# The order of two groups in the layer norms of an eight-layer kernel

## The chip, the cores and the metric

The kernel runs on one core of a Trainium2 chip. The metric is the time of one execution on the device, in microseconds (us); the median of several executions is compared. Engines are called by the profile's names: PE is TensorE (with PEld for its weight loads), DVE is VectorE, ACT is ScalarE, POOL is GpSimd, SP is SyncE. Each engine works through its own instruction stream in order, and the streams wait for each other, and for their own earlier instructions, at semaphores that the program places.

## The reference, cut to what matters

The input becomes a hidden state h of 8 batch entries x 164 tokens x 64 features. Eight layers follow (a Mamba block, three attentions and four mixtures of experts), each of the form

```python
h = h + layer(_layernorm(h, axis=-1))

def _layernorm(x, axis=-1, eps=1e-05):
    m = jnp.mean(x, axis=axis, keepdims=True)
    v = jnp.var(x, axis=axis, keepdims=True)
    return (x - m) / jnp.sqrt(v + eps)
```

Some layers normalize again inside: `ffn1` normalizes 16-wide heads twice, `ffn2` has two root mean square norms (no mean taken off), `ffn3` a second layer norm on the first one's result, and `mamba` two more norms.

## The kernel before

The batch is worked in two passes of four entries. In a pass the 4 x 164 tokens lie as tiles of 82 partitions (tokens) x 64 features, eight tiles in all, and the eight are two groups of four (`GROUPS = 2`, `U = 4`). One instruction on a group works on 82 x 256 numbers. Every layer is a function (`mamba`, `ffn0`, `attn1`, `ffn1`, `attn2`, `ffn2`, `attn3`, `ffn3`) that writes out each engine's instruction stream by hand, and all engines meet at a barrier between layers. Nothing of the next layer runs ahead of it.

A norm is made by `normalize` on DVE and `roots` on POOL. The document calls its steps by letters, with the group's number behind:

- R (L565): the sum over the features, `tensor_reduce`
- C (L568): the input less its mean, `scalar_tensor_tensor`
- S (L574): the squares, `tensor_tensor`
- Q (L577): the sum of the squares, `tensor_reduce`
- V (L580): variance plus eps, `tensor_scalar` on 82 x 4 numbers (82 x 16 for the heads of `ffn1`); it raises `var_ready`
- P (L595): on POOL, that to the power -0.5; it raises `rstd_ready`
- X (L583): the centred input times P's result, `tensor_tensor`; DVE waits for `rstd_ready` before it

Before the change DVE's order is R0 R1 C0 C1 S0 S1 Q0 Q1 V0 V1 X0 X1. A step of one group stands between two dependent steps of the other, and `wait_back(steps, dve, 1)` waits only for the instruction before the last one. The root mean square norm (`rms` in `ffn2`) has no R and C. In the single-group norms of `mamba` each step waits for the one just before it.

What takes the norm's result: in `mamba`, `ffn0`, `attn1`, `ffn1`, `attn2`, `attn3`, the second norm of `ffn3` and both `rms` calls of `ffn2`, X raises a semaphore per group and PE turns that group's tokens (L607, four transposes). In PE's stream both groups' transposes come first, and the first projection of group 0 only behind those of group 1:

```python
for g in range(GROUPS):
    pe.wait_ge(xn_ready, g + 1)
    turn_tokens(pe, w, g, tiles(w.xn, g)).then_inc(turned, 1)
for g in range(GROUPS):
    pe.wait_ge(xT_ready, g + 1)
    ...
```

`xT_ready` is raised by ACT, which copies the turned group from PSUM to `xT`; the projections of group g stand behind it.

In the other four uses of a pass (the first norms of `ffn2` and `ffn3`, and `heads_norm` twice in `ffn1`) DVE itself goes on with the result, behind X1. A pass thus has 13 norms of two groups, the kernel 26. POOL clears buffers at the start of some layers (`ffn1`, `attn2`, `ffn2`) before it comes to P0: its stream has these `memset`s first. In `ffn2` behind the second `rms`, DVE copies the turned tokens once more (L2315) and PE's router products (L2197) wait for that copy.

Of the kernel before, what the change touches and what calls it, by code (L numbers as in the profile page):

```python
# [12 lines left out]
ALU = mybir.AluOpType  # L13
ACT = mybir.ActivationFunctionType
X = mybir.AxisListType.X
# [43 lines left out]
def wide(ap, n):  # L59

    return ap.unsqueeze(2).broadcast_to([ap.shape[0], ap.shape[1], n])
# [490 lines left out]
def wait_back(steps, eng, back):  # L552

    eng.wait_ge(steps.sem, steps.n - back)


def normalize(dve, steps, groups, eps, var_ready, rstd_ready, base, centre=True, ready=None):

    back = len(groups) - 1
    f = groups[0][0].shape[2]
    if centre:
        for src, dst, squares, sums in groups:
            steps.did(dve.tensor_reduce(sums, src, X, ALU.add))  # L565
        for src, dst, squares, sums in groups:
            wait_back(steps, dve, back)
            steps.did(dve.scalar_tensor_tensor(out=dst, in0=wide(sums, f), scalar=1.0 / f, in1=src,  # L568
                                               op0=ALU.mult, op1=ALU.subtract, reverse1=True))
    for src, dst, squares, sums in groups:  # L570
        if centre:
            wait_back(steps, dve, back)
        x = dst if centre else src
        steps.did(dve.tensor_tensor(squares, x, x, ALU.mult))  # L574
    for src, dst, squares, sums in groups:
        wait_back(steps, dve, back)
        steps.did(dve.tensor_reduce(sums, squares, X, ALU.add))  # L577
    for i, (src, dst, squares, sums) in enumerate(groups):
        wait_back(steps, dve, back - i)
        dve.tensor_scalar(sums, sums, 1.0 / f, eps, ALU.mult, ALU.add).then_inc(var_ready, 1)  # L580
    for i, (src, dst, squares, sums) in enumerate(groups):
        dve.wait_ge(rstd_ready, base + i + 1)
        ins = dve.tensor_tensor(dst, dst if centre else src, wide(sums, f), ALU.mult)  # L583
        if ready is None:
            steps.did(ins)
        else:
            ins.then_inc(ready, 1)


def roots(pool, w, all_sums, var_ready, rstd_ready, base):  # L590
# [44 lines left out]
def mamba(nc, d, w):  # L635
# [3 lines left out]
    with ExitStack() as ctx:  # L639
# [241 lines left out]
        def _(dve):  # L881
            def one(src, dst, g):
                return [(tiles(src, g), tiles(dst, g), tiles(squares, g), sums[:, g * U:(g + 1) * U])]

            normalize(dve, v_step, per_group(w.h, w.xn, squares, sums), 1e-5, var_ready, rstd_ready, 0, ready=xn_ready)

            dve.wait_ge(zero_ready, 1)
# [123 lines left out]
            add_mix(1)  # L1011
            v_step.wait(dve)
            normalize(dve, v_step, one(w.xn, mix, 1), 1e-5, var_ready, rstd_ready, GROUPS + 1)
            gain(mix, w.m_ln1_g, 1)
            shift(mix, w.m_ln1_b, 1).then_inc(mixed, 1)
            for g in range(GROUPS):
                dve.wait_ge(ffn_ready, g + 1)
                dve.wait_ge(mixed, g + 1)
                v_step.did(dve.tensor_tensor(tiles(w.xn, g), tiles(mix, g), tiles(ffn, g), ALU.add))
                v_step.wait(dve)  # L1020
                normalize(dve, v_step, one(w.xn, w.xn, g), 1e-5, var_ready, rstd_ready, 2 * GROUPS + g)
                gain(w.xn, w.m_ln2_g, g)
                v_step.did(shift(w.xn, w.m_ln2_b, g))
                v_step.wait(dve)
                v_step.did(dve.tensor_tensor(tiles(w.h, g), tiles(w.h, g), tiles(w.xn, g), ALU.add))
# [1843 lines left out]
```

## Time and profile before

| | |
|---|---|
| median of 3 runs | 1553.88 us (1553.17 to 1557.0) |
| the profiled execution's own time | 1547.11 us |
| its span, first to last instruction | 1545.4 us |
| busy: PE, DVE, ACT, POOL | 971.0, 905.2, 533.1, 219.8 us |
| mean granted TensorE clock | 0.708 |

Busy time is the time in which an engine had an instruction running. No engine is busy for two thirds of the span: the kernel is a chain of short steps that pass from engine to engine. The clock is a share of TensorE's full 2.4 GHz.

### The profile page before, as it was taken

The numbers are of one execution on the slowest core, as the hardware profiler recorded it, in microseconds if no ns is written. First come the engines' busy times: TensorE is split into PE (matmuls) and PEld (weight loads), VectorE is DVE, ScalarE is ACT, GpSimd is POOL, SyncE is SP. The second block draws the span as 40 slices with busy tenths as digits, with TensorE's granted clock in tenths as the row PEclk, the third lists the DMA queues.
The fourth block names the chain that finished last, engine by engine and source line by source line (L and its number), as shares of the span: only waits on it lengthen the run. The fifth ranks groups of instructions, "written<-read, shape, count | busy, mean of one in ns | idle before, by whom it ended". The sixth has DMA issues, their size and how long they took to land. (4 is left out here: it accounts for less than half of the span.)

```text
span 1545.4 us, 18866 instructions
## 1 busy us (share of the span) xinstructions
PE 971.0 (63%) x6629; PEld 650.4 (42%) x6629; DVE 905.2 (59%) x2065; ACT 533.1 (34%) x1118; POOL 219.8 (14%) x268
## 2 busy tenths in 40 slices
PE   6447578677266766382665757867727676638266
PEld 3223436555234522162642333655523452216264
DVE  2458454475455557778445855447645555777844
ACT  0245112114040316858223521211304031685822
POOL 7025100102241000000102610010224100000010
PEclk9989587688586677555585968769758667755558
DMA  7200000000000000000000000000000000000000
GB/s 148 53 4 1 0 0 1 1 1 2 0 1 1 1 1 1 0 1 0 1 5 6 1 0 0 1 1 1 2 0 1 1 1 1 1 0 1 0 1 5
DMA packets 22696, 9.58 MB, mean 6 GB/s; under 512 B 20341, under 2 KB 22075, under 8 KB 22501
## 3 DMA queue, kind: packets, MB, share of 16 engines
q1 hardware_dynamic: 21060, 8.20, 2.8%
q8 instruction: 55, 0.90, 0.2%
q0 software_dynamic: 1536, 0.12, 0.1%
q14 instruction: 45, 0.36, 0.1%
HBM read 7.98 MB, written 0.34 MB: 5 GB/s over the span
## 5 line engine op out<-in xcount | busy, mean ns | idle before, releaser
L595 POOL TENSOR_TENSOR ffn_sums<-ffn_sums,neg_half 82x4 f32<-82x4 f32 (+1 forms) x36 | 50.8, 1425 | 544.7 <-DVE ffn_sums L580 544.7
L607 PE MATMUL banks<-ident,xn 82*64 82x82 f32 x112 | 21.1, 344 | 167.1 <-DVE xn L583 167.1
L2483 PE MATMUL banks<-ident,attn_frac 82*82 82x82 f32 x256 | 41.5, 343 | 107.4 <-DVE attn_frac L2734 83.1
L607 PEld LDWEIGHTS banks<-ident,xn 82*64 82x64 f32 x112 | 12.7, 159 | 174.0 <-DVE xn L583 174.0
L2483 PEld LDWEIGHTS banks<-ident,attn_frac 82*82 82x82 f32 x256 | 34.7, 190 | 111.5 <-DVE attn_frac L2734 84.5
L2500 PE MATMUL banks<-attn_vals,attn_aT 82*82 82x64 f32 x512 | 78.8, 347 | 0.0
L2500 PEld LDWEIGHTS banks<-attn_vals,attn_aT 82*82 82x82 f32 x512 | 74.3, 261 | 4.4 <-issue 2.5
L1784 ACT ACTIVATE ffn_probs<-banks 82x984 f32<-82x984 f32 x40 | 37.3, 982 | 99.5 <-PE banks L1665 99.5
L709 POOL TENSOR_TENSOR drive<-spread_b,dtx 128x328 f32<-128x328 f32 x64 | 57.3, 901 | 69.6 <-DVE dtx L933 35.6
L2588 ACT ACTIVATE attn_z<-attn_z,attn_peak 82x164 f32<-82x164 f32 x128 | 53.4, 419 | 29.5 <-DVE attn_peak L2699 29.5
L997 DVE TENSOR_TENSOR_SCAN state<-banks,drive 128x328 f32<-128x328 f32 x64 | 53.4, 834 | 14.4 <-issue 8.2
L1716 DVE TENSOR_REDUCE ffn_maxima<-banks 82x4 f32<-82x328 f32 x80 | 47.9, 660 | 14.0 <-PE banks L1684 14.0
L789 PE MATMUL banks<-prod,ident 128*128 128x328 f32 x128 | 52.8, 498 | 1.0 <-DVE prod L1005 1.0
L2512 PE MATMUL banks<-attn_kf,attn_qf 64*82 64x164 f32 x256 | 37.7, 432 | 20.0 <-DVE attn_z L2692 10.4
L1795 DVE SCALAR_TENSOR_TENSOR ffn_probs<-ffn_probs,causal 82x328 f32<-82x328 f32 x80 | 39.0, 537 | 18.7 <-ACT ffn_probs L1784 16.9
L1394 PE MATMUL banks<-attn_vals,attn_probs 82*82 82x65 f32 x256 | 48.3, 341 | 2.4 <-DVE attn_prod L1452 2.4
L1394 PEld LDWEIGHTS banks<-attn_vals,attn_probs 82*82 82x82 f32 x256 | 42.1, 254 | 3.4 <-issue 2.7
L2207 PE MATMUL banks<-ffn_x2T,f_w 64*128 64x328 f32 (+1 forms) x176 | 36.6, 561 | 8.6 <-DVE ffn_hh L2330 8.1
L2681 DVE TENSOR_SCALAR attn_low<-attn_low 82x656 f32<-82x656 f32 x32 | 15.9, 497 | 44.2 <-ACT attn_low L2571 44.2
L2512 PEld LDWEIGHTS banks<-attn_kf,attn_qf 64*82 64x82 f32 x256 | 24.5, 211 | 40.8 <-DVE attn_z L2692 16.9
L840 ACT ACTIVATE spread_b<-banks 128x328 f32<-128x328 f32 x64 | 28.3, 443 | 36.2 <-PE banks L740 36.0
L746 PE MATMUL banks<-bc_parts,sel_bc 96*128 96x328 bf16 x64 | 22.8, 357 | 25.9 <-DVE prod L1005 23.7
(546 smaller groups left out, 2657.7 us busy)
## 6 DMA issues: line engine op xcount, KB each, us to landing
n_sel_bc<-c_sel_bc_dram SPq DMA_DIRECT2D x1, 1536.0 KB, 10.1
image<-x_dram SPq DMA_DIRECT2D x18, 48.0 KB, 2.5
n_w<-L_ffn_w_dram SPq DMA_DIRECT2D x2, 320.0 KB
f_Wd<-L_ffn_Wd_dram SPq DMA_DIRECT2D x2, 256.0 KB
f_W<-L_ffn_W_dram SPq DMA_DIRECT2D x2, 256.0 KB
n_sel_expert<-c_sel_expert_dram SPq DMA_DIRECT2D x1, 510.0 KB, 11.6
n_w<-L_ffn_w_dram SPq DMA_DIRECT2D x1, 340.0 KB
out_dram<-h SPq DMA_DIRECT2D x2, 164.0 KB
```

The source lines that it names most:

```text
L595: pool.tensor_tensor(sums, sums, half, ALU.pow).then_inc(rstd_ready, 1)
L709: pool.tensor_tensor(drive[:, q % 3, :], spread_b[:, q % 3, :], dtx[:, g, :], ALU.mult).then_inc(drive_ready, 1)
L789: pe.matmul(ps[q // QG][:, 0:COLS], w.ident[:, :], prod[:, q % 3, :], start=(q % QG == 0), stop=(q % QG == QG - 1)).then_inc(y_sum, 1)
L997: dve.tensor_tensor_scan(state[:, q % 3, :], bank(DECAY_BANK, q), drive[:, q % 3, :], 0.0, ALU.mult, ALU.add).then_inc(scanned, 1)
L1394: last = pe.matmul(o, pr[:, t * TP:(t + 1) * TP], vals[:, 2 * b, hd, :], start=True, stop=(t == 0))
L1716: last = dve.tensor_reduce(out, both[:, :, :, (0, TP)[t]:(TP, W3)[t]], X, ALU.max)
L1784: act.activation(self.probs[:, i % 4, :, :], self.w.banks[0:TP, self.s_bank(i):self.s_bank(i) + 2, 0:2 * self.W3], ACT.Exp).then_inc(self. ...
L1795: last = dve.scalar_tensor_tensor(out=four[:, :, c, :], in0=four[:, :, c, :], scalar=2.0, in1=each(self.w.causal01[:, 0:TP], 4), op0=ALU.m ...
L2483: last = pe.transpose(ps[4 + par][0:TP, (2 * c + t) * TP:(2 * c + t + 1) * TP], frac[:, i, par, c, t * TP:(t + 1) * TP], w.ident[0:TP, 0:TP])
L2500: last = pe.matmul(o, aT[:, j % 2, par, (2 * c + t) * TP:(2 * c + t + 1) * TP], vals[:, 2 * (tile // 2) + t, hd * D:(hd + 1) * D], start=F ...
L2512: last = pe.matmul(ps[2 * (j % 2) + par][0:TP, c * SEQ:(c + 1) * SEQ], qf[rows, g, 2 * pair + c, at:at + TP], kf[rows, g, 2 * pair + c, ke ...
L2588: last = act.activation(head, head, ACT.Exp, scale=0.125, bias=peak[:, i, m:m + 1], accum_out=total[:, i, m:m + 1])
```

## The change

`normalize` writes the same instructions in another order. For one group nothing changes. For two groups DVE's order becomes R0 C0 S0 Q0 V0 R1 C1 S1 X0 Q1 V1 X1, and within a group each of R, C, S, Q and V waits for the instruction just before it. X0, the first group's scaling, stands behind S1, and Q1 behind it waits for S1 alone. In the root mean square norm the order becomes S0 Q0 V0 S1 X0 Q1 V1 X1 (before: S0 S1 Q0 Q1 V0 V1 X0 X1). Nothing is added or taken away on any engine; POOL, PE, ACT and SP keep their streams.

```diff
@@ def normalize(dve, steps, groups, eps, var_ready, rstd_ready, base, centre=True, ready=None):
-    back = len(groups) - 1
     f = groups[0][0].shape[2]
-    if centre:
-        for src, dst, squares, sums in groups:
-            steps.did(dve.tensor_reduce(sums, src, X, ALU.add))
-        for src, dst, squares, sums in groups:
-            wait_back(steps, dve, back)
-            steps.did(dve.scalar_tensor_tensor(out=dst, in0=wide(sums, f), scalar=1.0 / f, in1=src,
-                                               op0=ALU.mult, op1=ALU.subtract, reverse1=True))
-    for src, dst, squares, sums in groups:
-        if centre:
-            wait_back(steps, dve, back)
-        x = dst if centre else src
-        steps.did(dve.tensor_tensor(squares, x, x, ALU.mult))
-    for src, dst, squares, sums in groups:
-        wait_back(steps, dve, back)
-        steps.did(dve.tensor_reduce(sums, squares, X, ALU.add))
-    for i, (src, dst, squares, sums) in enumerate(groups):
-        wait_back(steps, dve, back - i)
-        dve.tensor_scalar(sums, sums, 1.0 / f, eps, ALU.mult, ALU.add).then_inc(var_ready, 1)
-    for i, (src, dst, squares, sums) in enumerate(groups):
+
+    def scale(i):
+        src, dst, squares, sums = groups[i]
         dve.wait_ge(rstd_ready, base + i + 1)
         ins = dve.tensor_tensor(dst, dst if centre else src, wide(sums, f), ALU.mult)
         if ready is None:
             steps.did(ins)
         else:
             ins.then_inc(ready, 1)
+
+    for i, (src, dst, squares, sums) in enumerate(groups):
+        if centre:
+            steps.did(dve.tensor_reduce(sums, src, X, ALU.add))
+            steps.wait(dve)
+            steps.did(dve.scalar_tensor_tensor(out=dst, in0=wide(sums, f), scalar=1.0 / f, in1=src,
+                                               op0=ALU.mult, op1=ALU.subtract, reverse1=True))
+            steps.wait(dve)
+        x = dst if centre else src
+        steps.did(dve.tensor_tensor(squares, x, x, ALU.mult))
+        if i:
+            scale(i - 1)
+        if i and ready is None:
+            wait_back(steps, dve, 1)
+        else:
+            steps.wait(dve)
+        steps.did(dve.tensor_reduce(sums, squares, X, ALU.add))
+        steps.wait(dve)
+        dve.tensor_scalar(sums, sums, 1.0 / f, eps, ALU.mult, ALU.add).then_inc(var_ready, 1)
+    scale(len(groups) - 1)
```

## Rows read from the trace of the kernel before

**Rows 1.** The profile's page: busy time by engine, and POOL's costliest group

```profile
PE 971.0 (63%) x6629; PEld 650.4 (42%) x6629; DVE 905.2 (59%) x2065; ACT 533.1 (34%) x1118; POOL 219.8 (14%) x268
...
L595 POOL TENSOR_TENSOR ffn_sums<-ffn_sums,neg_half 82x4 f32<-82x4 f32 (+1 forms) x36 | 50.8, 1425 | 544.7 <-DVE ffn_sums L580 544.7
```

**Rows 2.** Timeline, ffn0's norm: start us, length us, engine, line, count, idle before

```profile
185.15 0.74 DVE L565 TENSOR_REDUCE ffn_sums<-h 82x4 f32<-82x256 f32 x2 [1.79 <-PEq L2789]
...
187.81 0.28 DVE L580 TENSOR_SCALAR ffn_sums<-ffn_sums 82x4 f32<-82x4 f32 x2
188.04 1.98 POOL L595 TENSOR_TENSOR ffn_sums<-ffn_sums,neg_half 82x4 f32<-82x4 f32 x2 [6.50 <-DVE ffn_sums L580]
189.08 0.42 DVE L583 TENSOR_TENSOR xn<-xn,ffn_sums 82x256 f32<-82x256 f32 x1 [0.99 <-POOL ffn_sums L595]
...
190.05 0.42 DVE L583 TENSOR_TENSOR xn<-xn,ffn_sums 82x256 f32<-82x256 f32 x1 [0.55 <-POOL ffn_sums L595]
190.34 0.44 ACT L1143 ACTIVATE xT<-banks 64x328 f32<-64x328 f32 x1 [3.96 <-PE banks L607]
190.53 0.46 PEld L607 LDWEIGHTS banks<-ident,xn 82*64 82x64 f32 x4 [0.52 <-DVE xn L583]
...
190.95 0.55 PEld L1117 LDWEIGHTS banks<-xT,f_W 128*128 128x128 f32 x2
```

**Rows 3.** Timeline, a single-group norm of mamba: every step waits for the last

```profile
169.20 0.42 DVE L565 TENSOR_REDUCE sums<-xn 82x4 f32<-82x256 f32 x1
...
171.01 0.17 DVE L580 TENSOR_SCALAR sums<-sums 82x4 f32<-82x4 f32 x1
...
172.29 0.42 DVE L583 TENSOR_TENSOR xn<-xn,sums 82x256 f32<-82x256 f32 x1 [1.12 <-POOL sums L595]
```

**Rows 4.** Timeline, ffn2's first norm, POOL's last memset and the first rms

```profile
471.29 0.74 DVE L565 TENSOR_REDUCE ffn_sums<-h 82x4 f32<-82x256 f32 x2 [1.33 <-PEq L2789]
...
472.81 0.95 POOL L1643 MEMSET ffn_maxima<- 82x1024 f32 x1
...
476.27 0.42 DVE L583 TENSOR_TENSOR xn<-xn,ffn_sums 82x256 f32<-82x256 f32 x1 [0.56 <-POOL ffn_sums L595]
476.73 0.76 DVE L574 TENSOR_TENSOR ffn_squares<-xn 82x256 f32<-82x256 f32 x2
...
480.31 0.42 DVE L583 TENSOR_TENSOR ffn_rn<-xn,ffn_sums 82x256 f32<-82x256 f32 x1 [0.55 <-POOL ffn_sums L595]
```

**Rows 5.** Timeline, attn2's norm: POOL's memset and DVE's V pair

```profile
427.93 1.81 POOL L1500 MEMSET attn_dots<- 128x2048 f32 x1 [10.13 <-POOLq L2789]
...
430.62 0.28 DVE L580 TENSOR_SCALAR attn_sums<-attn_sums 82x4 f32<-82x4 f32 x2
```

**Rows 6.** Timeline, ffn1's first norm: POOL's last memset, the V pair, X0, X1

```profile
292.00 1.81 POOL L1643 MEMSET ffn_maxima<- 82x2048 f32 x1
...
292.78 1.05 DVE L580 TENSOR_SCALAR ffn_sums<-ffn_sums 82x4 f32<-82x4 f32 x2
...
295.02 0.42 DVE L583 TENSOR_TENSOR xn<-xn,ffn_sums 82x256 f32<-82x256 f32 x1 [1.18 <-POOL ffn_sums L595]
...
295.99 0.42 DVE L583 TENSOR_TENSOR xn<-xn,ffn_sums 82x256 f32<-82x256 f32 x1 [0.56 <-POOL ffn_sums L595]
```

**Rows 7.** Timeline, the first heads norm of ffn1: both P, X0, X1

```profile
392.69 5.76 POOL L595 TENSOR_TENSOR ffn_sums<-ffn_sums,neg_half 82x16 f32<-82x16 f32 x2 [19.04 <-DVE ffn_sums L580]
395.62 0.43 DVE L583 TENSOR_TENSOR ffn_f_n<-ffn_f_n,ffn_sums 82x256 f32<-82x256 f32 x1 [2.88 <-POOL ffn_sums L595]
398.49 0.42 DVE L583 TENSOR_TENSOR ffn_f_n<-ffn_f_n,ffn_sums 82x256 f32<-82x256 f32 x1 [2.44 <-POOL ffn_sums L595]
```

**Rows 8.** Timeline, behind ffn2's second rms: X1, the router's weight loads, DVE's copy

```profile
520.10 0.42 DVE L583 TENSOR_TENSOR ffn_rn<-xn,ffn_sums 82x256 f32<-82x256 f32 x1 [0.55 <-POOL ffn_sums L595]
...
521.47 2.31 PEld L2197 LDWEIGHTS banks<-f_routerT,ffn_x2T 128*82 128x82 f32 x16 [0.44 <-issue]
521.84 0.49 DVE L2315 COPY ffn_x2T<-banks 64x328 f32<-64x328 f32 x1 [0.48 <-ACT ffn_x2T L2257]
```

## The prediction

> **What bounds the kernel now.** I read the page first, for whether an engine is full. None is: PE is busy for 63% of the span, DVE for 59%, and the group of the powers shows POOL idle for 544.7 us before it, waiting for DVE [rows 1]. So the kernel is bound by chains through waits, and a norm counts by when its result leaves. Next I read the timeline of one norm, ffn0's [rows 2]. All times below count from R0's start. R0 starts at 185.15 and V0 at 187.81; the eight instructions between come in 2.66 us, one every 0.333. V0 and V1 are 0.11 apart (0.28 for the pair, 0.17 for one). P0 starts 0.23 behind V0, X0 1.27 behind V0 at 3.93, X1 at 4.90, since P1 follows P0 on POOL (the pair takes 1.98). Then comes PE: the second group's four loads start at 190.53, and the projection's first load stands at 190.95, 0.90 behind X1's start and just as those four end. ACT's copy of group 0 ends at 190.78, so group 0's data has been there for 0.17. The reader is to see that group 0's projection waits for group 1's turning, for PE's stream has it in front. X1, not X0, is the norm's exit. In the uses in which DVE goes on itself, what follows stands behind X1 as well: X1 at 476.27, the next norm's S0 at 476.73 [rows 4].
>
> The other price is that of a step that waits for the one just before it. The old order never pays it, but mamba's single-group norm does [rows 3]: four steps in 1.81 us, 0.4525 each, and V to X 1.28.
>
> **The change, part by part.** No instruction is added or removed. The order moves on DVE alone; no DMA and no SP work is touched.
>
> *Group 0's chain.* R0, C0, S0, Q0 at 0.4525 each put V0 at 1.81 instead of 2.66, which is 0.85 earlier. R1 follows 0.11 later at 1.92, C1 at 2.38, S1 at 2.83, and DVE is free for X0 at 3.16. P0's result allows X0 at 1.81 + 1.28 = 3.09, so S1 ends last, by 0.07: X0 at 3.16, 0.77 earlier than before. That lead buys nothing where group 0's projection stands behind group 1's turning.
>
> *Group 1's chain.* Q1 now stands behind X0 at 3.49, V1 at 3.95, and P1 has nobody in front of it any more but starts late: X1 at 3.95 + 1.28 = 5.23. What waits behind Q1 and V1 is P1 on POOL, then X1, then PE's second turning with every projection behind it. Before, X1 stood at 4.90 in ffn0 and in both norms of ffn3: +0.33 for these three. In ffn2's first norm it stood at 4.98 [rows 4], and mamba, attn1, attn2 and attn3 repeat that: +0.25 for these four. Sum of the seven, 1.00 + 1.00 = 2.00 us in a pass.
>
> *attn2's memset.* POOL clears its buffer until 429.74, and V0 would come at 430.62 - 0.85 = 429.77 [rows 5]. It just misses it; I take nothing. If it were touched, the cost is hundredths.
>
> *ffn1's first norm.* POOL's last memset runs from 292.00 to 293.81, and the V pair that starts at 292.78 takes 1.05 us instead of 0.28, to 293.83 [rows 6]: it is held until the memset ends. P0 stands behind the same memset in POOL's stream, so X0 can't come earlier than its 295.02, whatever V0 does. Behind it now come 0.33 for X0, 0.45 for Q1 and 1.28 to X1: 297.08 against 295.99, +1.09. (Should V0 hold DVE until 293.83, then R1, C1 and S1 end at about 295.1, just as X0 comes due: at most 0.1 more.)
>
> *The heads norms.* P takes 2.9 here, X0 stands 2.93 behind P0's start [rows 7]. P0 moves by 0.85 to 391.84, X0 to 394.77, Q1 to 395.10, V1 to 395.55, P1 to 395.78, X1 to 398.71 against 398.49: +0.22, twice.
>
> *ffn2's first norm.* POOL's memset runs from 472.81 to 473.76, that is from 1.52 to 2.47 [rows 4]. The old V0 at 2.66 missed it; the new one at 1.81 falls into it. The nearest row is ffn1's held pair [rows 6], so I take V0 as held to 2.47 and, DVE being in order, R1 behind it: C1 2.92, S1 3.38, X0 3.71, Q1 4.04, V1 4.49, X1 5.77, +0.79. The other bound is that nothing is held, +0.25.
>
> *The two rms norms.* They have no R and C, so there is little to fill P0's time. V0 at 0.91, S1 1.02, X0 at 0.91 + 1.28 = 2.19, and Q1 may not start before X0: 2.52, V1 2.97, X1 4.25, against 480.31 - 476.73 = 3.58 [rows 4]: +0.67. In the second rms PE's router products for group 1, the ninth of 16 loads from 521.47 at 0.14 each, start at 522.6, while DVE's copy of group 1 ends at 522.33 and group 0's shows 0.12 from such an end to the load [rows 8]. That leaves a slack of 0.15, so +0.52 there.
>
> *Sum.* 2.00 + 1.09 + 0.44 + 0.79 + 0.67 + 0.52 = 5.51 us in a pass, 11.0 in both. Each is at a place where all engines wait, and the layers end at barriers, so I see nothing that would take it up again. The profiled execution took 1547.11, of which 1.7 lie outside its span; with 11.0 it is 1558.1. The median of the runs shown lies 6.8 above it, 1553.88, and the same 11.0 on it gives 1564.9. Bounds: without ffn2's hold, 9.9; with the 0.1 in ffn1 and as much at ffn2, 11.5; the runs themselves spread by 3.8 us. The likeliest case's own range is 1560 to 1570.
>
> *A rule against the row.* The wait for the step just before costs 0.4525 - 0.333 = 0.12 a step in the rows [rows 2, 3]. The Trainium skill, "VectorE: DVE Perf Modes", section "The DRAIN you can't avoid", says that chained DVE instructions take as long with a semaphore after each as with one behind the last. The rows do not bear this out for this kernel: independent steps of 0.41 us start 0.333 apart, dependent ones of the same size 0.4525. By the rule this chain would be shorter; that is rival 2.
>
> **The rivals.** About 0.3% or 4.7 us is what a measurement of this kernel can tell from no change.
>
> 1. *The late X1 is taken up* (about no change, 1554 to 1558). It would need a later step of the layer that waits for something not delayed. For: chains have slack somewhere, as the router's 0.15 [rows 8]. Against: behind X1 in ffn0 PE's next load follows without a gap [rows 2]. More than half of the 11.0 would have to vanish. Chance 9%.
>
> 2. *The waits cost nothing and the chain gets shorter* (the other side). All dependent steps at 0.333: V0 1.33, X0 2.61, Q1 2.94, V1 3.27, X1 4.55. That is -0.35 for three norms, -0.43 for four and for ffn2's first (its V0 then comes before the memset), -0.38 twice for the heads, but +0.97 in ffn1, +0.31 and +0.16 in the rms: -2.5 a pass, -5.0 in all, 1548.9. It decides where a dependent step costs under about 0.37. Against it stands the single-group norm [rows 3]. Chance 4%.
>
> 3. *Group 0's lead is worth something.* If the projections went by ACT's copy of group 0 alone, nine norms a pass would gain 0.77: -14 us, 1540. PE's stream forbids it, and the copy's end and the second turning are 0.17 apart already. Chance 2%.
>
> 4. *POOL's power blocks DVE.* P0 (now 2.04 to 3.04) runs beside C1 and S1, which it never did. If an instruction of DVE with two inputs were held by it, C1 would wait until 3.04 and X1 come 0.66 later in seven norms, about 0.75 in the heads and 0.7 to 0.8 in ffn1's and ffn2's first: 7.6 a pass, 15.2 in all, 1580. Against it: X0 starts at 189.08 beside P1 (which runs to 190.02) and takes its plain 0.42 [rows 2]; so does X0 of the heads beside a power of 2.9 us, 0.43 [rows 7]. The Trainium skill, "SBUF — State Buffer", section "Who interferes with whom", has a rule that a DVE instruction with two SBUF inputs contends with a GpSimd instruction that reads SBUF, and these rows do not show it. Chance 5%.
>
> **How the numbers follow.** My forecast has 80%. The predicted time is its 1564.9. The range 1557 to 1573 reaches to the upper part of rival 1 and adds the spread of the runs on both sides of the likeliest; it leaves out rivals 2, 3 and 4, most of rival 1 and a few per cent of the main case. Faster by over 0.3%: most of rival 2 and all of rival 3, 5%. Within 0.3%: rival 1 and the edge of the main case and of rival 2, 11%. Slower: 84%.
>
> **What would show it.** In the changed kernel's timeline: C0, S0, Q0, V0 0.45 apart; X0 at about 3.16 from R0's start and X1 at 5.23 (ffn0); X1 at 4.25 in the first rms, and in ffn1's first norm X1 2.06 behind X0 against 0.97 before; ffn2's first V0 stretched to the end of POOL's memset; PE's first projection still 0.90 behind X1. The mean clock (0.708 in the table) should not move: PE waits before each projection now as before. The prediction is wrong if X1 leaves earlier than before, if C1 or S1 stretch beside P0, or if the layers' lengths don't grow by X1's delay.

## The result, and the profile after

The changed kernel takes 1563.07 us (median of 8 runs, 1558.88 to 1568.25). The kernel before takes 1551.32 (8 runs on the same chip, 1546.95 to 1557.28). The ratio is 1.0072, with a 95% interval of 1.0048 to 1.0097: slower by 0.7%, 11.75 us between the medians. The profiled execution took 1560.54, its span 1558.9.

The page shows the same work, and POOL's powers waiting for DVE as before [rows 1]. The busy times rose little (PE by 2.6, DVE by 14.1, POOL by 2.0) though no instruction was added. Most of DVE's rise is the new order's doing, a smaller part is waiting counted as work; the last section works it out.

```profile
PE 973.6 (62%) x6629; PEld 652.7 (42%) x6629; DVE 919.3 (59%) x2065; ACT 534.2 (34%) x1118; POOL 221.8 (14%) x268
...
L596 POOL TENSOR_TENSOR ffn_sums<-ffn_sums,neg_half 82x4 f32<-82x4 f32 (+1 forms) x36 | 52.5, 1458 | 551.7 <-DVE ffn_sums L587 551.7
```

In the changed kernel R is L572, C L574, S L578, Q L585, V L587, P L596 and X L564. The timeline of ffn0's norm, to be laid beside [rows 2] (start, length, engine, line, count, idle before):

```profile
184.03 0.42 DVE L572 TENSOR_REDUCE ffn_sums<-h 82x4 f32<-82x256 f32 x1 [1.79 <-PEq L2790]
184.48 0.42 DVE L574 SCALAR_TENSOR_TENSOR xn<-ffn_sums,h 82x256 f32<-82x256 f32 x1
...
185.84 0.17 DVE L587 TENSOR_SCALAR ffn_sums<-ffn_sums 82x4 f32<-82x4 f32 x1
185.91 0.41 DVE L572 TENSOR_REDUCE ffn_sums<-h 82x4 f32<-82x256 f32 x1
186.08 1.00 POOL L596 TENSOR_TENSOR ffn_sums<-ffn_sums,neg_half 82x4 f32<-82x4 f32 x1 [5.67 <-DVE ffn_sums L587]
186.35 0.42 DVE L574 SCALAR_TENSOR_TENSOR xn<-ffn_sums,h 82x256 f32<-82x256 f32 x1
186.81 0.42 DVE L578 TENSOR_TENSOR ffn_squares<-xn 82x256 f32<-82x256 f32 x1
187.15 0.41 DVE L564 TENSOR_TENSOR xn<-xn,ffn_sums 82x256 f32<-82x256 f32 x1
187.49 0.41 DVE L585 TENSOR_REDUCE ffn_sums<-ffn_squares 82x4 f32<-82x256 f32 x1
187.93 0.17 DVE L587 TENSOR_SCALAR ffn_sums<-ffn_sums 82x4 f32<-82x4 f32 x1
188.17 1.00 POOL L596 TENSOR_TENSOR ffn_sums<-ffn_sums,neg_half 82x4 f32<-82x4 f32 x1 [1.09 <-DVE ffn_sums L587]
189.21 0.42 DVE L564 TENSOR_TENSOR xn<-xn,ffn_sums 82x256 f32<-82x256 f32 x1 [1.11 <-POOL ffn_sums L596]
189.68 0.45 PEld L608 LDWEIGHTS banks<-ident,xn 82*64 82x64 f32 x4 [1.61 <-DVE xn L564]
190.10 0.55 PEld L1118 LDWEIGHTS banks<-xT,f_W 128*128 128x128 f32 x2
```

Read from R0 at 184.03: V0 at 1.81 (before 2.66), X0, the line at 187.15, at 3.12 (3.93), but X1 at 5.18 (4.90). The first group's chain gained 0.8 and the second's lost 0.28. PE's first projection still stands behind X1, by 0.89. So the layer starts its real work 0.28 later. POOL shows the new hole: 1.09 of idle between the two powers, which before followed each other at once.

There are three places where POOL's buffer clearing or a long power meets the norm. First comes ffn1's first norm, beside [rows 6]; R0 starts at 289.56:

```profile
291.37 1.90 DVE L587 TENSOR_SCALAR ffn_sums<-ffn_sums 82x4 f32<-82x4 f32 x1
291.44 1.81 POOL L1644 MEMSET ffn_maxima<- 82x2048 f32 x1
291.45 1.82 DVE L572 TENSOR_REDUCE ffn_sums<-h 82x4 f32<-82x256 f32 x1
293.32 0.42 DVE L574 SCALAR_TENSOR_TENSOR xn<-ffn_sums,h 82x256 f32<-82x256 f32 x1
293.41 1.20 POOL L596 TENSOR_TENSOR ffn_sums<-ffn_sums,neg_half 82x4 f32<-82x4 f32 x1 [0.17 <-DVE ffn_sums L587]
...
294.65 0.42 DVE L564 TENSOR_TENSOR xn<-xn,ffn_sums 82x256 f32<-82x256 f32 x1 [0.45 <-POOL ffn_sums L596]
...
296.71 0.42 DVE L564 TENSOR_TENSOR xn<-xn,ffn_sums 82x256 f32<-82x256 f32 x1 [1.12 <-POOL ffn_sums L596]
```

V0 and R1 take 1.90 and 1.82 in place of 0.17 and 0.41: both end with the memset, at 293.25 to 293.27. The four steps before V0 kept their 0.41 to 0.42, though POOL's earlier memsets ran beside them. C1 can't start before, and X1 comes at 7.15 instead of 5.87. The same in ffn2's first norm (R0 at 473.95), with the first rms behind it, beside [rows 4]:

```profile
475.46 0.95 POOL L1644 MEMSET ffn_maxima<- 82x1024 f32 x1
475.76 0.68 DVE L587 TENSOR_SCALAR ffn_sums<-ffn_sums 82x4 f32<-82x4 f32 x1
475.83 0.60 DVE L572 TENSOR_REDUCE ffn_sums<-h 82x4 f32<-82x256 f32 x1
...
479.88 0.42 DVE L564 TENSOR_TENSOR xn<-xn,ffn_sums 82x256 f32<-82x256 f32 x1 [1.12 <-POOL ffn_sums L596]
480.33 0.42 DVE L578 TENSOR_TENSOR ffn_squares<-xn 82x256 f32<-82x256 f32 x1
...
481.31 0.41 DVE L578 TENSOR_TENSOR ffn_squares<-xn 82x256 f32<-82x256 f32 x1
481.48 1.11 POOL L596 TENSOR_TENSOR ffn_sums<-ffn_sums,neg_half 82x4 f32<-82x4 f32 x1 [1.64 <-DVE ffn_sums L587]
482.63 0.42 DVE L564 TENSOR_TENSOR ffn_rn<-xn,ffn_sums 82x256 f32<-82x256 f32 x1 [0.90 <-POOL ffn_sums L596]
...
484.69 0.42 DVE L564 TENSOR_TENSOR ffn_rn<-xn,ffn_sums 82x256 f32<-82x256 f32 x1 [1.12 <-POOL ffn_sums L596]
```

X1 of the first norm stands at 5.93 (before 4.98), that of the rms 4.36 behind its S0 (3.58). Last the first heads norm, beside [rows 7]; P takes 2.90, and here the hole between the powers can be seen best (394.20 + 2.90 = 397.10, then nothing until 398.16):

```profile
394.20 2.90 POOL L596 TENSOR_TENSOR ffn_sums<-ffn_sums,neg_half 82x16 f32<-82x16 f32 x1 [19.81 <-DVE ffn_sums L587]
398.16 2.90 POOL L596 TENSOR_TENSOR ffn_sums<-ffn_sums,neg_half 82x16 f32<-82x16 f32 x1 [1.07 <-DVE ffn_sums L587]
```

Norm by norm, X1's delay in one pass, predicted and measured:

| | predicted | measured |
|---|---|---|
| ffn0, ffn3 twice | 3 x 0.33 | 3 x 0.28 |
| mamba, attn1, attn2, attn3 | 4 x 0.25 | 4 x 0.25 |
| ffn1's first | 1.09 | 1.28 |
| heads | 2 x 0.22 | 2 x 0.26 |
| ffn2's first | 0.79 | 0.95 |
| first rms | 0.67 | 0.78 |
| second rms, as far as the next products saw it | 0.52 | 0.63 |
| sum | 5.51 | 6.00 |

Twice 6.00 is 12.0 us; the medians differ by 11.75. The two profiled executions differ by 13.5 in their spans, and 0.9 of that lies ahead of the first norm, in code that is the same.

The sum holds for the whole, not for each layer. From R0 to the next layer's R0, mamba is 2.0 shorter in pass 1 and 2.1 longer in pass 2, for an X1 that is 0.25 later. attn3 is 0.4 longer and 0.8 shorter, ffn2 2.7 and 1.6 longer for 2.4. The only layer that grew more than its X1s in both passes is ffn1, by 3.3 and 3.6. The busy times by window of that layer in pass 1, before and after (stretch, length, busy time of PE, PEld, DVE, ACT, POOL, then the mean granted clock):

```profile
290.12:427.96 137.84, 80.06 (x1076) 62.44 (x1076) 78.02 (x193) 31.30 (x53) 25.51 (x27) 0.72 0.01 1
```

```profile
289.56:430.66 141.10, 82.02 (x1076) 63.95 (x1076) 80.25 (x193) 31.61 (x53) 25.80 (x27) 0.71 0.00 1
```

The layer grew by 3.3 where its X1s account for 1.28 + 2 x 0.26 = 1.8. The mean clock is a mix of the two levels, 1.2 and 2.4 GHz, and PE's busy time for the same 1076 instructions rose by 2.0. This excess is no scatter: two kernels of the next section have the same ffn1 as the changed one (group 0's lead used, and the rms norms alone), and in the six passes of the three traces it took 140.3 to 141.1.

### The profile page after: what moved, and what is told of

Its sections match the earlier page's. It is cut to its first block and busy times, and to the rows that moved or that the text cites. A ratio compares the mean times of both kernels' runs of the same rounds, so it can differ in the third digit from the quotient of the medians.

```text
span 1558.9 us, 18866 instructions
## 1 busy us (share of the span) xinstructions
PE 973.6 (62%) x6629; PEld 652.7 (42%) x6629; DVE 919.3 (59%) x2065; ACT 534.2 (34%) x1118; POOL 221.8 (14%) x268
## 5 line engine op out<-in xcount | busy, mean ns | idle before, releaser
L596 POOL TENSOR_TENSOR ffn_sums<-ffn_sums,neg_half 82x4 f32<-82x4 f32 (+1 forms) x36 | 52.5, 1458 | 551.7 <-DVE ffn_sums L587 551.7
L998 DVE TENSOR_TENSOR_SCAN state<-banks,drive 128x328 f32<-128x328 f32 x64 | 53.5, 835 | 14.1 <-issue 7.6
```

The lines of the kernel that those rows point to most:

```text
L596: pool.tensor_tensor(sums, sums, half, ALU.pow).then_inc(rstd_ready, 1)
L998: dve.tensor_tensor_scan(state[:, q % 3, :], bank(DECAY_BANK, q), drive[:, q % 3, :], 0.0, ALU.mult, ALU.add).then_inc(scanned, 1)
```

## The experiments

Line numbers shift by a few from kernel to kernel; the letters stay. Each kernel ran on one chip in turn with the kernel before, whose median there was 1551.9 (23 runs) for the strict old order, X0 last, the memset behind the powers and two ahead, and 1551.45 (19 runs) for the others.

**Do the waits cost by themselves?** The old order, with every step waiting for the one just before it, and nothing moved.

```diff
-    back = len(groups) - 1
+    back = 0
...
-        wait_back(steps, dve, back - i)
+        wait_back(steps, dve, 0)
```

> The old order R0 R1 C0 C1 S0 S1 Q0 Q1 V0 V1 X0 X1, but from C0 on each step waits for the one just before it. It asks whether a wait for the last step costs anything where another group's step stands between. My theory (a dependent step is 0.45 us behind its forerunner, an independent one 0.33): V0 at 3.5 us behind R0 instead of 2.66, X1 in ffn0 at 5.75 instead of 4.90, in the rms norms 3.94 instead of 3.58, and some 17 us in all over the kernel before, ratio 1.011. Rival 2 (the waits cost nothing): V0 stays at 2.66 and the ratio is 1.000.

Measured: 1565.76 (4 runs), ratio 1.0099 (1.0076 to 1.0123). In ffn0 the steps of this kernel, R0 at 184.45:

```profile
185.23 0.87 DVE L568 SCALAR_TENSOR_TENSOR xn<-ffn_sums,h 82x256 f32<-82x256 f32 x2
...
187.95 0.24 DVE L580 TENSOR_SCALAR ffn_sums<-ffn_sums 82x4 f32<-82x4 f32 x2
...
190.20 0.42 DVE L583 TENSOR_TENSOR xn<-xn,ffn_sums 82x256 f32<-82x256 f32 x1 [0.55 <-POOL ffn_sums L595]
```

A pair of C takes 0.87 where it took 0.74 to 0.75, V0 comes at 3.50 instead of 2.66, and X1 at 5.75 instead of 4.90. In the same order of work the waits alone cost 14 us, where the X1s of all norms add up to some 18. Rival 2 falls: a wait for the step just before is worth 0.12, and a neighbour's step put between two dependent ones hides it.

**How much of the loss is X0's place?** The changed kernel, with X0 behind V1; the chains stay depth first.

```diff
         steps.did(dve.tensor_tensor(squares, x, x, ALU.mult))
-        if i:
-            scale(i - 1)
-        if i and ready is None:
-            wait_back(steps, dve, 1)
-        else:
-            steps.wait(dve)
+        steps.wait(dve)
...
-    scale(len(groups) - 1)
+    for i in range(len(groups)):
+        scale(i)
```

> The changed order with one part undone: X0 stands behind V1 again (R0 C0 S0 Q0 V0 R1 C1 S1 Q1 V1 X0 X1). It asks how much of the late X1 is X0's place in front of Q1 and how much the waits. My theory: ffn0's X1 at 4.97 (changed kernel 5.18, before 4.90); the heads' X1 at 7.85 (8.95, 8.69), since the second power follows the first without a gap; rms X1 at 3.29 (4.36, 3.58), ffn1's first norm 6.4 (7.15, 5.87). In all 2 to 3 us under the kernel before, ratio 0.998, 14 us under the changed one. Theory that the waits alone make the loss: X1 stays near the changed kernel's and the ratio near 1.007.

Measured: 1551.94 (12 runs), ratio 0.9995 (0.9977 to 1.0014). Nearly the whole loss is gone. The heads norm shows why, with R0 at 390.48; POOL's two powers are one stretch again:

```profile
392.53 5.76 POOL L592 TENSOR_TENSOR ffn_sums<-ffn_sums,neg_half 82x16 f32<-82x16 f32 x2 [19.82 <-DVE ffn_sums L582]
...
398.33 0.42 DVE L564 TENSOR_TENSOR ffn_f_n<-ffn_f_n,ffn_sums 82x256 f32<-82x256 f32 x1 [2.44 <-POOL ffn_sums L592]
```

X1 stands at 7.85, against 8.95 in the changed kernel and 8.69 before. The rms falls to 3.27 (4.36, 3.58), ffn1's first norm to 6.51 and ffn2's to 5.29, 0.64 less each. In ffn0 only 0.10 is won (5.08), since there X0 found its power ready and waited for nothing. Q1 comes 0.22 earlier (at 3.24 for 3.46), and half of that goes again because P1, now just behind X0, takes 1.11 for 1.00. The gains add up to some 6.4 us a pass by these rows (the second rms counted as far as the next products see it), 12.7 in both, and the medians differ by 11.1. In ffn1 the sum holds by itself: the layer takes 138.33 and 138.15 at the changed kernel's mean clock of 0.71, 2.8 less in each pass, and its X1s give 0.64 + 2 x 1.10 = 2.84.

**How much is the memset?** The changed kernel, with POOL's last clearing moved behind its powers in ffn1 and behind those of the first rms in ffn2.

```diff
-            sm.pool_prepare(pool)
             roots(pool, w, [s for s, in per_group(sums)], var_ready, rstd_ready, 0)
+            sm.pool_prepare(pool)
...
-            sm.pool_prepare(pool)
             for i in range(3):
                 roots(pool, w, [s for s, in per_group(sums)], var_ready, rstd_ready, i * GROUPS)
+                if i == 1:
+                    sm.pool_prepare(pool)
```

> The changed order, with POOL's memset of ffn_maxima moved behind the powers of ffn1's first norm and of ffn2's first rms. It takes away what holds V0. My theory: V0 in ffn1 takes 0.17 us instead of 1.90, X1 stands at 5.23 instead of 7.15; in ffn2 5.23 instead of 5.93; 5.2 us less than the changed kernel in both passes, and up to 4 more if TensorE's clock rises as early as before; ratio to the kernel before 1.002 to 1.004. If V0's length came from somewhere else than the memset, nothing moves and the ratio stays at 1.007.

Measured: 1552.57 (12 runs), ratio 1.0000 (0.9984 to 1.0017), more than the expected 1.002 to 1.004. ffn1's first norm, R0 at 289.18, and the layer:

```profile
290.99 0.17 DVE L587 TENSOR_SCALAR ffn_sums<-ffn_sums 82x4 f32<-82x4 f32 x1
...
294.33 1.80 POOL L1644 MEMSET ffn_maxima<- 82x2048 f32 x1
294.42 0.42 DVE L564 TENSOR_TENSOR xn<-xn,ffn_sums 82x256 f32<-82x256 f32 x1 [1.11 <-POOL ffn_sums L596]
```

```profile
289.18:426.95 137.77, 80.12 (x1076) 62.38 (x1076) 78.91 (x193) 31.32 (x53) 25.55 (x27) 0.72 0.00 1
```

V0 is back at 0.17 and X1 comes at 5.24 instead of 7.15, in ffn2 at 5.23 instead of 5.93. That is 2.6 a pass, 5.2 in both; the medians differ by 10.5. ffn1 alone went from 141.10 to 137.77, 3.3 for an X1 that comes 1.9 earlier, and by 3.6 in pass 2, with the mean clock back from 0.71 to 0.72. ffn2 gave 1.6 and 2.3 for its 0.70, at 0.71 and 0.72 for 0.68 and 0.71. So about half of this gain is not the norms' own; it goes with the clock.

Either edit takes back nearly all of the loss, 11.1 and 10.5, together more than there was. They are not shares of the 11.75: the new order also wins something (V0 is 0.85 earlier), and the clock comes on top.

The same edit on the kernel before:

> The kernel before with nothing changed but POOL's memset of ffn_maxima, moved behind the powers as in memset_behind. It asks what that memset costs the old order. My theory: ffn1's X1 at 4.98 instead of 5.87, nothing else, 2 us in both passes, ratio 0.999. The change then made the memset's cost 3 us larger by itself. If the old order pays as much for it as the changed one, ratio 0.994.

Measured: 1551.76 (12 runs), ratio 1.0004 (0.9987 to 1.0021). X1 in ffn1 comes at 4.99 instead of 5.87, 1.8 us in both passes. The medians show nothing of it, but the interval reaches down to 0.9987, so they don't rule it out. In this trace the layer itself, ffn1 in pass 1 and pass 2, is longer than in the kernel before (137.84 and 137.40, both at 0.72), though its X1 is earlier, and PE is busy longer for the same instructions:

```profile
287.48:426.15 138.67, 81.99 (x1076) 64.30 (x1076) 77.28 (x194) 31.58 (x53) 25.48 (x27) 0.71 0.00 1
1025.09:1166.17 141.08, 84.62 (x1076) 65.84 (x1076) 77.24 (x193) 31.57 (x53) 25.46 (x27) 0.69 0.00 1
```

So an earlier X1 doesn't always bring a higher clock; why it fell here is not shown. How far a layer can move with nothing changed in it shows in the same kernel's mamba layer, pass 1 and pass 2, the same program as in the kernel before, which has 102.34 at 0.80 and 99.93 at 0.74 there:

```profile
82.53:182.47 99.94, 65.84 (x252) 34.80 (x252) 69.96 (x145) 42.78 (x94) 34.55 (x39) 0.81 0.00 1
816.50:920.23 103.73, 72.04 (x252) 38.13 (x252) 70.08 (x146) 42.80 (x94) 34.76 (x39) 0.70 0.00 1
```

One layer, one code, 3.8 us apart; DVE, ACT and POOL are equal, PE is busy 6.2 longer.

**Is group 0's lead worth something if PE takes it up?** The changed kernel; in mamba and ffn0 the two loops over the groups in PE's stream become one, and in ACT's likewise, so that a group is projected before the next is turned.

```diff
             for g in range(GROUPS):
                 pe.wait_ge(xn_ready, g + 1)
                 turn_tokens(pe, w, g, tiles(w.xn, g)).then_inc(turned, 1)
-            for g in range(GROUPS):
                 pe.wait_ge(xT_ready, g + 1)
```

> The changed kernel with the streams of PE and ACT in mamba and ffn0 made to use group 0's lead: PE projects group 0 in front of turning group 1, ACT copies and evicts group 0 in front of copying group 1. It tests rival 3, that X0's 0.77 us are worth something. My theory: PE's first projection in ffn0 about 5.0 behind R0 instead of 6.1, but group 1 is turned after it instead of beside it, so that the layer is within 0.3 us of the changed kernel's; ratio to before 1.005 to 1.007. If the lead counts once the streams allow it: 0.8 us or more in each of four layers, ratio under 1.005.

Measured: 1570.39 (4 runs), ratio 1.0108 (1.0069 to 1.0147). In ffn0, R0 at 186.33:

```profile
191.20 0.50 PEld L1115 LDWEIGHTS banks<-xT,f_W 128*128 128x128 f32 x2 [0.83 <-ACT xT L1141]
...
193.55 0.45 PEld L608 LDWEIGHTS banks<-ident,xn 82*64 82x64 f32 x3 [0.37 <-issue]
194.83 0.50 PEld L1115 LDWEIGHTS banks<-xT,f_W 128*128 128x128 f32 x2 [0.83 <-ACT xT L1141]
```

The first projection starts at 4.87 instead of 6.07, but group 1's turning now queues behind all of group 0's products, with 0.83 of waiting for ACT's copy on each group, and group 1's projection starts only at 8.50. The last of the projections' loads starts at 9.76 instead of 9.56, and the next product's first load (`f_Wg`) at 10.30 instead of 10.04. That is the 0.3 us that was expected. But the layer takes 43.78 and 43.59, against 40.38 and 40.90, and the ratio is above both expectations. The next stretch shows where the rest comes from, first in the changed kernel, then in this one:

```profile
194.07:200.48 6.41, 6.41 (x50) 5.93 (x48) 0.19 (x1) 1.94 (x3) 0.00 (x0) 0.76 0.01 3
196.63:205.30 8.67, 8.67 (x50) 8.01 (x48) 0.19 (x1) 1.87 (x3) 0.00 (x0) 0.50 0.00 0
```

The same products take 8.67 at the lower level where they took 6.41 at a mean of 0.76, and the rest of the layer is 0.9 longer at 0.84 for 0.92. attn1 behind it, whose code is unchanged, also takes 66.5 for 65.2 and 64.8, at 0.60 for 0.63. Rival 3's premise, that the lead has a buyer, holds for the first product and not for the layer: by the order of work alone the layer loses 0.3, and most of the measured loss goes with the clock. What the order would be worth at an equal clock is not shown.

**The rms norms alone.** The changed kernel, with the old order where there is no R and C (`if not centre`: S0 S1 Q0 Q1 V0 V1 X0 X1).

> The changed kernel with the rms norms alone in the old order (S0 S1 Q0 Q1 V0 V1 X0 X1). My theory: X1 back from 4.36 to 3.58 in both rms norms and ffn2 1.4 us shorter than the changed kernel's, but for what the clock does. A rival: in the second rms DVE's copies and the router hide it, and ffn2 gets only 0.8 us shorter.

Measured: 1554.68 (1 run). X1 of the rms is back at 3.58, and ffn2 takes 98.54 and 98.56, where the changed kernel has 101.28 and 100.40 and the kernel before 98.62 and 98.81. By X1's 0.78 and the second's 0.63 it should win 1.4 a pass; it won 2.7 and 1.8. That X1 comes back is shown; whether the excess in the layer is the clock's or chance, one run can't tell.

**A better order?** The trace suggests one: put between the first group's dependent steps only as much of the second group as hides their waits, and no step of DVE that waits for POOL before V1. That is R0 R1 C0 C1 S0 Q0 V0 S1 Q1 V1 X0 X1, in the rms S0 S1 Q0 V0 Q1 V1 X0 X1.

```diff
+    elif not centre:
+        order = [(2, 0, None), (2, 1, None), (3, 0, 1), (4, 0, 0), (3, 1, 1), (4, 1, 0)]
+    else:
+        order = [(0, 0, None), (0, 1, None), (1, 0, 1), (1, 1, 1), (2, 0, 1), (3, 0, 0), (4, 0, 0), (2, 1, 2), (3, 1, 0), (4, 1, 0)]
+    for k, i, back in order:
+        step(k, i, back)
+    for i in range(len(groups)):
+        scale(i)
```

(A triple is the step R, C, S, Q, V as 0 to 4, the group, and how many instructions back its wait reaches.)

> A third order: R0 R1 C0 C1 S0 Q0 V0 S1 Q1 V1 X0 X1 (rms: S0 S1 Q0 V0 Q1 V1 X0 X1). Group 0 gains two steps only, group 1's last three stand where POOL works. My theory, from the steps of 0.33 and 0.45: ffn0's X1 at 4.6 (before 4.90, changed 5.18), rms 3.37 (3.58, 4.36), heads 8.4 (8.69, 8.95), ffn1's first 6.0 (5.87, 7.15): some 6 us less than before, ratio 0.996. P0 starts here just behind S1, a DVE instruction with two inputs; if its read waits for S1's, P0 takes 1.1 to 1.2 us instead of 1.00 as in three places of the changed kernel. Theory that a depth-first turn costs whatever its depth: ratio over 1.003.

Measured: 1542.91 (5 runs), ratio 0.9940 (0.9921 to 0.9958). ffn0, R0 at 184.91:

```profile
187.14 0.17 DVE L585 TENSOR_SCALAR ffn_sums<-ffn_sums 82x4 f32<-82x4 f32 x1
187.21 0.41 DVE L581 TENSOR_TENSOR ffn_squares<-xn 82x256 f32<-82x256 f32 x1
187.38 2.09 POOL L604 TENSOR_TENSOR ffn_sums<-ffn_sums,neg_half 82x4 f32<-82x4 f32 x2 [6.08 <-DVE ffn_sums L585]
...
189.50 0.42 DVE L564 TENSOR_TENSOR xn<-xn,ffn_sums 82x256 f32<-82x256 f32 x1 [0.55 <-POOL ffn_sums L604]
```

V0 comes at 2.23 and P1 follows P0 without a hole: X1 at 4.59, 0.31 earlier than before, in attn1 4.59 against 4.98, in the heads 8.38 against 8.69. By all X1s it should win 7.7 us in both passes, and the medians differ by 9.0. Here too the sum holds for the whole alone: attn1 takes 65.87 and 65.81, for 64.79 and 64.65 before, at 0.60 for 0.64, and ffn1 4.0 and 1.3 more, while ffn0 in pass 1 takes 2.6 less and attn3 0.9 and 1.9 less.

The last kernel takes for each kind of norm what did best: this order for the layer norms, depth first with X0 last for the heads and the rms, and the memset behind the powers.

> The best order for each kind of norm put together: the 82 x 64 layer norms as R0 R1 C0 C1 S0 Q0 V0 S1 Q1 V1 X0 X1, the heads norms and the rms norms one group behind the other with X0 last, and POOL's memset of ffn_maxima behind the powers. From the X1 of the runs so far against before: -0.31 in three norms, -0.38 in four, ffn1's first 4.6 instead of 5.87, ffn2's first 4.6 instead of 4.98, heads 7.85 instead of 8.69 twice, rms 3.27 instead of 3.58 twice: 6.1 us a pass, 12 us in all, ratio 0.992, and a few us to either side by TensorE's clock. If the norm's exit did not set the layers' lengths, the ratio would stay near two_ahead's 0.994.

Measured: 1541.37 (8 runs, lowest 1535.43), ratio 0.9940 (0.9913 to 0.9968). X1 at 4.59 in ffn0, 4.60 in ffn1 and in ffn2, 7.85 in the heads, 3.27 in the rms. By these rows it has 6.4 us a pass, 12.9 in both, and 10.1 came, at a granted clock of 0.695. It beats the kernel before and the changed one, but is not told apart from the simpler order just above, which has 9.0. The interval holds the expected 0.992 as well as 0.994, which the expectation gave for the case that a norm's exit does not set its layer's length, so this run doesn't decide between them.

## Why the prediction was right

The direction, the size and the mechanism were as predicted: 1564.9 against 1563.07, 11.0 us lost against 11.75. The loss was 0.7 short and the base, a median of three, 2.6 above the median of eight; the two errors offset each other in part.

*The order's own cost.* "X0 at about 3.16 from R0's start and X1 at 5.23" was 3.12 and 5.18. Dependent steps stood 0.45 apart, R1 0.08 behind V0 instead of 0.11. X1, not X0, was the exit: the projection followed it by 0.89.

*Where it sits.* The prediction adds up terms by norm. With X0 moved alone, nearly all of the loss went (1.0072 to 0.9995), most in the heads and the rms, 1.1 each. Those are the norms in which X0 comes to DVE long before its power is done, and Q1, V1 and P1 wait behind it. Set against the kernel before, the heads' term is small (0.26) only because two large ones cancel: the earlier V0 wins 0.84, and X0's place loses 1.10.

*The memset.* The prediction chose the bound on which ffn2's V0 is held, and it was the true one: V0 ended with the memset. The term (0.79) was 0.16 short, that for ffn1 (1.09) 0.19 short. In ffn1 and the rms the mis-sized step is P0, taken as 1.00 and measured as 1.20 and 1.11. In ffn2 the path was wrong too, and the error small by luck: the prediction had R1 run behind the held V0, C1 at 2.92 and S1 as what X0 waits for. R1 was drawn out beside V0 and ended with it, C1 stood at 2.54 and S1 at 3.00, and X0 waited for P0, which took 1.19.

*attn2's memset.* Nothing was taken, and X1 there stands at 5.23, 0.25 later as in attn1.

*The clock, and luck.* "The mean clock should not move": over all runs it didn't, with a median of 0.702 in the changed kernel and 0.702 in the 23 and the 19 runs of the kernel before. The profiled execution before had 0.708, near the upper end of those runs (0.689 to 0.709), the changed one 0.702. In ffn1 it did move, in both passes. From the mean clock and the length, the time at the full level there was 61.4 us before and with the memset moved, and 58.0 in the changed kernel and with X0 last. An estimate from this: the 3.4 us less at full level cost 1.5 to 1.8 us, which is what ffn1's growth of 3.3 and 3.6 leaves beside its X1s' 1.8. With the memset moved the ratio fell by 0.7%, where the norms' own rows give 0.33%; with it moved in the old order nothing was gained. The prediction has no term for this. That its sum met the loss to 1 us is more than the method can promise: the same bookkeeping was off by some 4 us for the strict old order, 5 for the moved memset and 6 for group 0's lead. The range of 16 us was not too wide.

*The rivals.* Rival 1 (taken up later) fell by the total, 11.75 lost where X1s give 12.0; the only place seen to take something up is the second rms (0.15). The sign that was named, each layer longer by X1's delay, was not met layer by layer, since mamba, attn2 and attn3 scatter by more than the 0.25 asked of them. Rival 2 fell with the old order made strict. Rival 3 fell: with PE's stream as it is X0's lead buys nothing, and the streams changed to use it made the kernel slower, mostly at a lower clock. Rival 4 fell as it stood: C1 and S1 took 0.42 beside P0 everywhere. What does happen is the reverse, a power held by DVE, which is the last section's subject.

What stays open: why the granted clock of ffn1, and of ffn0 when group 0's lead is used, answers so strongly to small shifts. No run here varied the clock alone.

## What to carry to other kernels

When two chains share an engine and both pass through another one, the exit is the second chain's: count what stands before its last step, not when the first result leaves. Fill a dependent step's wait with one neighbour's step, and don't put an instruction that waits for another engine ahead of steps that don't, above all where that engine is slow (1.1 us each in the heads and the rms here, 0.1 in ffn0). After moving a small step earlier, look at what the other engines do at its new time: the old V0 missed ffn2's memset by 0.19 us, the new one lost half a us to it and took the step behind it along.

## What the runs showed of the hardware

**A power that starts just behind a DVE instruction with two inputs takes longer.** P0 takes 1.00 in ffn0, where R1, with one input, runs at its start. In ffn1 it starts 0.09 behind C1 and takes 1.20, in ffn2 0.09 behind C1 and takes 1.19, in the first rms 0.17 behind S1 and takes 1.11. With X0 last it happens to P1 in ffn0:

```profile
187.07 0.41 DVE L564 TENSOR_TENSOR xn<-xn,ffn_sums 82x256 f32<-82x256 f32 x1
187.24 1.11 POOL L592 TENSOR_TENSOR ffn_sums<-ffn_sums,neg_half 82x4 f32<-82x4 f32 x1 [0.88 <-DVE ffn_sums L582]
```

In each case the power ends 1.28 to 1.29 behind the start of DVE's instruction, as if its 1.00 began 0.28 behind it. The order two ahead, which puts P0 0.17 behind S1, shows it again: 1.11 in ffn0, and 3.01 for 2.90 in the heads. A power that is already running holds nothing: C1 starts 0.27 behind P0 in ffn0 and takes 0.42. The Trainium skill, "SBUF — State Buffer", section "Who interferes with whom", says that a DVE instruction with two SBUF inputs contends with a GpSimd instruction that reads SBUF, and that who issues first decides. The rows agree where DVE is first, at 0.1 to 0.2 us a time, and show nothing of it where POOL is first.

**A memset on POOL holds a DVE instruction of 82 x 4 numbers to its end, and the next one with it.** V0's record is 1.90 us long in ffn1 and 0.68 in ffn2. R1, which waits for nothing and has one input, is drawn out as well (1.82 and 0.60). Of the steps it is V that is held: R0, C0, S0 and Q0 keep their 0.41 to 0.42 beside the memsets in front.

**Busy time can grow with no work added.** DVE's was 905.2 us before and 919.3 in the changed kernel. With the memset moved behind the powers, where nothing is held, it is 916.3, so the hold counts for 3.0 of the 14.1. The strict old order, with no record stretched by more than 0.03, has 916.9. The rest thus comes from the waits: independent instructions of 0.41 start 0.333 apart, so their records overlap and the overlap is counted once; dependent ones of 0.42 stand 0.45 apart and don't overlap.

**Layers with the same program differ by up to 3.8 us** (mamba, 99.9 to 103.7) with the granted clock (0.81 and 0.70), so a change of a few us can't be read from one length of such a layer, only from the starts inside the norm. Not every layer scatters so: the six lengths of the changed kernel's ffn1 lie within 0.9 us.
